# Second weights' products and squares between the matched columns of a graph layer's first softmax

## The diff under test

The products are no longer done ahead of the matching: two are done at every odd chunk (matched column) of the first 32. The largest value is replaced by a bound: ScalarE squares each row block between its own items and sums the squares, VectorE adds the 16 sums at chunk 40, and the scale is made in three parts at chunks 40, 46 and 52, with TensorE's two small steps after items 10 and 11. The scale takes four more small instructions, which turn a sum of squares into a power of two. ScalarE makes the first high piece after item 14 and the other three after the matching, and VectorE makes the low pieces after its matching, ahead of the wait for the gathers. Of the source columns 15 are gathered, so 64 are matched.

```diff
@@ -661,6 +661,9 @@
 class SecondWeights:
 
 
+    FIRST_SQUARE = 2
+    TOP_AT, TURN_AFTER, MIDDLE_AT, BROADCAST_AFTER, END_AT = 40, 10, 46, 11, 52
+    FIRST_HIGH = 14
 
     def __init__(self, nc, c, io, m):
         self.nc, self.c, self.io = nc, c, io
@@ -669,10 +672,12 @@
         self.flat = [t.rearrange("p k n -> p (k n)") for t in (c.w2h, c.w2l)]
         self.a2 = m.sb("a2", [128, 2, D])
         self.junk = c.w2l[:].rearrange("p k n -> p (k n)").bitcast(F32)[:, 0:2 * D].rearrange("p (n d) -> p n d", n=2)
+        self.squares = m.sb("squares", [128, KC])
         self.bank = m.ps("bank", [128, 512])
         self.scales = Scales(nc, c, m, self.bank[0:4, 128:256], self.bank[:, 16:20])
         self.w2_in = [m.sem(f"w2_in{k}") for k in range(KC)]
-        self.a_in, self.steps, self.hi, self.lo = (m.sem(n) for n in ("a_in", "steps", "hi", "lo"))
+        self.a_in, self.products, self.squared, self.steps, self.hi, self.lo = (m.sem(n) for n in (
+            "a_in", "products", "squared", "steps", "hi", "lo"))
 
     def sync(self, sp):
         for n, name in enumerate(("a2_src", "a2_dst")):
@@ -680,44 +685,74 @@
         for k in range(KC):
             sp.dma_start(self.w2[:, k, 0:D], self.io["W2"][128 * k:128 * k + 128, :]).then_inc(self.w2_in[k], 16)
 
-    def vector(self, dve):
+    def beside_vector(self, dve, j):
+
         nc, c = self.nc, self.c
-        ch = Chain(dve, self.steps)
-        ch.put(nc.vector.memset(self.w2[:, :, D + 2:W2C], 0.0))
-        dve.wait_ge(self.a_in, 32)
-        for k in range(KC):
+        if j == 0:
+            self.ch = Chain(dve, self.steps)
+            self.pc = Chain(dve, self.products)
+            self.pc.put(nc.vector.memset(self.w2[:, :, D + 2:W2C], 0.0))
+            dve.wait_ge(self.a_in, 32)
+        if j % 2 == 1 and j // 2 < KC:
+            k = j // 2
+            self.pc.wait()
             dve.wait_ge(self.w2_in[k], 16)
             for n in range(2):
-                ch.put(nc.vector.tensor_tensor_reduce(
+                self.pc.put(nc.vector.tensor_tensor_reduce(
                     out=self.junk[:, n], in0=self.w2[:, k, 0:D], in1=self.a2[:, n], scale=1.0, scalar=0.0,
                     op0=ALU.mult, op1=ALU.add, accum_out=self.w2[:, k, D + n:D + n + 1]))
-            ch.wait()
-        ch.link(nc.vector.tensor_reduce(c.top[:, 1:2], self.raw[:], AX.X, ALU.max, apply_absolute_value=True))
-        self.scales.vector(dve, ch)
+        if j == self.TOP_AT:
+            dve.wait_ge(self.squared, KC)
+            self.ch.link(nc.vector.tensor_reduce(c.top[:, 1:2], self.squares[:], AX.X, ALU.add))
+            self.scales.begin()
+        if j == self.MIDDLE_AT:
+            self.scales.middle(dve, self.ch)
+        if j == self.END_AT:
+            self.scales.end(dve, self.ch, squared=1)
+
+    def rest(self, dve):
+
+        nc, c, ch = self.nc, self.c, self.ch
+        self.pc.wait()
         for i, hi, lo, raw in part_pieces(*self.flat, self.raw[:]):
             dve.wait_ge(self.hi, i + 1)
             nc.vector.scalar_tensor_tensor(out=lo, in0=raw, scalar=c.scale[:, 1:2], in1=hi, op0=ALU.mult,
                                            op1=ALU.subtract).then_inc(self.lo, 1)
-
         ch.put(nc.vector.tensor_scalar(c.scale[:, 8:9], c.scale[:, 4:5], 1.0 / SX, None, ALU.mult))
         ch.put(nc.vector.tensor_scalar(c.scale[:, 9:10], c.scale[:, 4:5], 1.0 / SX, c.scale[:, 2:3], ALU.mult, ALU.mult))
         ch.put(nc.vector.tensor_scalar(c.scale[:, 10:11], c.scale[:, 2:3], -1.0, None, ALU.mult))
         ch.put(nc.vector.tensor_tensor(c.scale[:, 11:12], c.scale[:, 5:6], c.scale[:, 6:7], ALU.mult))
         ch.link(nc.vector.tensor_scalar(c.b1s[:], c.b1[:], c.scale[:, 2:3], None, ALU.mult))
 
-    def scalar(self, act):
+    def beside_scalar(self, act, i):
+
+        nc = self.nc
+        if i >= self.FIRST_SQUARE:
+            for k in range(2 * (i - self.FIRST_SQUARE), min(2 * (i - self.FIRST_SQUARE) + 2, KC)):
+                act.wait_ge(self.products, 2 * k + 3)
+                nc.scalar.activation(self.c.w2h[:, k], self.w2[:, k], ACT.Square, accum_out=self.squares[:, k:k + 1])\
+                    .then_inc(self.squared, 1)
+        if i == self.FIRST_HIGH:
+            self.high(act, 0)
+
+    def high(self, act, n):
         act.wait_ge(self.scales.scale_ready, 1)
-        for _, hi, _, raw in part_pieces(*self.flat, self.raw[:]):
-            self.nc.scalar.activation(hi, raw, ACT.Copy, scale=self.c.scale[:, 1:2]).then_inc(self.hi, 1)
-
-    def tensor(self, pe):
-        self.scales.tensor(pe)
+        for i, hi, _, raw in part_pieces(*self.flat, self.raw[:]):
+            if i == n:
+                self.nc.scalar.activation(hi, raw, ACT.Copy, scale=self.c.scale[:, 1:2]).then_inc(self.hi, 1)
+
+    def beside_tensor(self, pe, i):
+
+        if i == self.TURN_AFTER:
+            self.scales.turn(pe)
+        if i == self.BROADCAST_AFTER:
+            self.scales.broadcast(pe)
 
 
 
 LOWS = 128
 HIGHS = -(-N // LOWS)
-GATHERED = 19
+GATHERED = 15
 
 
 class Match:
@@ -799,7 +834,7 @@
         ch.link(nc.vector.tensor_tensor(self.left[:, 1], self.left[:, 0], self.tab[:, 1], ALU.subtract))
         nc.vector.tensor_copy(self.tab[:, 2], self.left[:, 1]).then_inc(self.tab_ready, 1)
 
-    def vector(self, dve):
+    def vector(self, dve, more=None):
         nc, of = self.nc, self.together
 
         def add(p):
@@ -813,6 +848,8 @@
 
         for j, (_, side, at, n) in enumerate(self.chunks):
             values, p = self.values[side], j // of
+            if more:
+                more.beside_vector(dve, j)
             dve.wait_ge(self.rows_done, j + 1)
             if p >= 2 and j % of == 0:
                 dve.wait_ge(self.sums, p - 1)
@@ -830,7 +867,7 @@
         add(len(self.chunks) // of - 1)
         dve.wait_ge(self.sums, len(self.chunks) // of)
 
-    def scalar(self, act):
+    def scalar(self, act, more=None):
         nc = self.nc
         act.wait_ge(self.highs_ready, 1)
 
@@ -849,6 +886,8 @@
             nc.scalar.activation(self.apart[:, i % 2, 0:n], self.spread[i % 2][:, 0:n], ACT.Abs, bias=self.minus[:])\
                 .then_inc(self.apart_ready, 1)
             one_hot(i)
+            if more:
+                more.beside_scalar(act, i)
 
     def turn(self, pe):
         c = self.c
@@ -862,7 +901,7 @@
                                c.ident[0:HIGHS, 0:HIGHS])
         ins.then_inc(self.tab_turned, 1)
 
-    def tensor(self, pe):
+    def tensor(self, pe, more=None):
         pe.wait_ge(self.lows_ready, 1)
         pe.wait_ge(self.tab_ready, 1)
 
@@ -891,6 +930,8 @@
             ins.then_inc(self.spread_done, 1)
             if i:
                 look(i - 1)
+                if more:
+                    more.beside_tensor(pe, i - 1)
         look(len(self.items) - 1)
 
 
@@ -995,9 +1036,9 @@
             dve.wait_ge(shut_turned, 1)
             ch.link(nc.vector.tensor_copy(shut_t[:], pe_t[0:H, 0:3, 0:EP]))
             match.prepare(dve, ch)
+            match.vector(dve, more)
             if more:
-                more.vector(dve)
-            match.vector(dve)
+                more.rest(dve)
             if H > 1:
                 dve.wait_ge(got_src, 16 * GATHERED)
                 dve.wait_ge(got_dst, 16 * EC)
@@ -1048,9 +1089,10 @@
 
         @block.scalar
         def _(act):
+            match.scalar(act, more)
             if more:
-                more.scalar(act)
-            match.scalar(act)
+                for n in range(1, PIECES):
+                    more.high(act, n)
             act.wait_ge(shifted, 1)
             nc.scalar.activation(ex[:], l[:], ACT.Exp).then_inc(exps, 1)
             act.wait_ge(shifted, 2)
@@ -1063,9 +1105,7 @@
                 ins = pe.transpose(pe_t[0:H, n, 0:EP], shut[:, n:n + 1].broadcast_to([EP, H]), c.ident[0:EP, 0:EP])
             ins.then_inc(shut_turned, 1)
             match.turn(pe)
-            if more:
-                more.tensor(pe)
-            match.tensor(pe)
+            match.tensor(pe, more)
             for n, (out, end, at) in enumerate(((a, EC - 1, 0), (b, 0, 2), (a, EC - 1, 0), (b, 0, 2))):
                 pe.wait_ge(edge_ready, H * (n + 1))
                 pe.transpose(pe_t[0:H, 3, 0:EP], out[:, :, end], c.ident[0:EP, 0:EP]).then_inc(turned, 1)
```

## The program it belongs to

```python
def _gat_layer(x, src, dst, W, a_src, a_dst, b, heads, d_out, concat):
    h = (x @ W).reshape(N, heads, d_out)
    as_n = jnp.einsum('nhd,hd->nh', h, a_src)
    ad_n = jnp.einsum('nhd,hd->nh', h, a_dst)
    e = jax.nn.leaky_relu(as_n[src] + ad_n[dst], NEG_SLOPE)
    e_max = jax.lax.stop_gradient(jax.ops.segment_max(e, dst, num_segments=N))
    ex = jnp.exp(e - e_max[dst])
    denom = jax.ops.segment_sum(ex, dst, num_segments=N)
    alpha = ex / (denom[dst] + 1e-16)
    ...

h = _gat_layer(x, src, dst, W1, a1_src, a1_dst, b1, HEADS, HID, True)     # 4 heads of 512
h = jax.nn.elu(h)
out = _gat_layer(h, src, dst, W2, a2_src, a2_dst, b2, 1, OUT_DIM, False)  # W2 is 2048 x 768
```

## Where the time went without the edit

| | |
|---|---|
| time, median of 3 | 3949.11 us (3943.14 to 3952.52) |
| profiled execution | 3951.36 us, span 3949.6 us |
| TensorE busy | 3571.4 us, 90% of the span |
| VectorE busy | 2411.8 us, 61% |
| ScalarE busy | 1569.9 us, 40% |
| GpSimd busy | 756.1 us, 19% |

### Profiler output for the unedited kernel

How to read it: one execution, slowest core, us unless ns; L and a number is a source line. 1 busy time by engine, 2 the same in 40 slices (tenths; PEclk the granted TensorE clock), 3 DMA queues, 4 the chain that set the end, 5 groups by cost and what they waited for, 6 DMA issues and landing times. The chain is left out here.

```text
span 3949.6 us, 68088 instructions
## 1 busy us (share of the span) xinstructions
PE 3571.4 (90%) x22134; PEld 2154.7 (55%) x22135; DVE 2411.8 (61%) x5450; ACT 1569.9 (40%) x2596; POOL 756.1 (19%) x1376
## 2 busy tenths in 40 slices
PE   6725499999999999999999999999999996488998
PEld 3511365665565566566556556656655654355665
DVE  7579665465556556555555654654555526699998
ACT  6412344344334434433433443443343325144444
POOL 1256310000000001000000000100000000367665
PEclk8868799999999999999999999999999998699999
DMA  9620111211111111121111111112111100488887
GB/s 245 157 80 4 59 38 40 58 37 44 48 42 46 43 46 50 39 58 37 45 48 41 47 41 42 56 38 59 38 44 48 50 16 11 116 234 241 230 232 215
DMA packets 146225, 302.61 MB, mean 77 GB/s; under 512 B 83695, under 2 KB 83774, under 8 KB 141710
## 3 DMA queue, kind: packets, MB, share of 16 engines
q1 hardware_dynamic: 117531, 205.18, 18.0%
q0 software_dynamic: 27168, 92.72, 8.8%
q10 hardware_dynamic: 1175, 0.07, 0.0%
HBM read 260.43 MB, written 93.94 MB: 90 GB/s over the span
## 5 line engine op out<-in xcount | busy, mean ns | idle before, releaser
L1666 PE MATMUL lay_pm<-w,lay_gh 128*128 128x512 f16 x2560 | 903.3, 378 | 0.0
L1632 PE MATMUL lay_pm<-lay_zh,w1h 128*128 128x500 f16 x1920 | 718.5, 374 | 3.8 <-issue 3.6
L1633 PE MATMUL lay_pm<-lay_zl,w1h 128*128 128x500 f16 x1920 | 718.4, 374 | 0.0
L1634 PE MATMUL lay_pm<-lay_zh,w1l 128*128 128x500 f16 x1920 | 718.4, 374 | 0.0
L1667 PE MATMUL lay_pm<-w,lay_gh 128*128 128x258 f16 x2560 | 699.5, 273 | 0.0
L1280 POOL DMA_INDIRECT lay_raw<-in_x_dram,lay_idx x190 | 195.9, 1031 | 2466.2 <-PE lay_pz L1598 1587.9
L1540 ACT ACTIVATE lay_ex<-lay_pm,b1c,scale 128x500 f32<-128x500 f32 x320 | 245.5, 767 | 809.3 <-PE lay_pm L1634 809.3
L1666 PE MATMUL lay_pm<-w,lay_gl 128*128 128x512 f16 x1280 | 483.9, 378 | 0.0
L1531 ACT ACTIVATE lay_rows_hi<-lay_raw,lay_bias,lay_scale 128x768 f16<-128x768 f32 x190 | 194.8, 1025 | 633.4 <-DMA lay_raw<-in_x_dram,lay_idx 633.4
L1439 DVE TENSOR_SCALAR lay_ex<-lay_ex,scale 128x500 f32<-128x500 f32 x320 | 153.7, 480 | 461.7 <-ACT lay_ex L1540 459.2
L1666 PEld LDWEIGHTS lay_pm<-w,lay_gh 128*128 128x128 f16 x2560 | 250.7, 98 | 281.4
(11 more groups left out here) (354 smaller groups left out, 5627.1 us busy)
## 6 DMA issues: line engine op xcount, KB each, us to landing
x<-in_x_dram SPq DMA_DIRECT2D x20, 1500.0 KB, 6.8
out_x<-x SPq DMA_DIRECT2D x100, 288.0 KB
out_own<-h SPq DMA_DIRECT2D x100, 288.0 KB
out_dram<-out_x SPq DMA_DIRECT2D x100, 288.0 KB
lgt_x<-in_x_dram SPq DMA_DIRECT2D x20, 1344.0 KB
h<-lay_h SPq DMA_DIRECT2D x80, 336.0 KB
w<-in_L_gnn_W_dram SPq DMA_DIRECT2D x6, 1024.0 KB, 19.7
sm_wraw<-in_L_gnn_W_dram SPq DMA_DIRECT2D x16, 384.0 KB, 10.3
```

The costliest lines, as they stand in the source:

```text
L1632: pe.matmul(o, c.w1h[:, d, cols], zh[:, d, h], start=(d == 0), stop=False)
L1633: pe.matmul(o, c.w1h[:, d, cols], zl[:, d, h], start=False, stop=False)
L1634: ins = pe.matmul(o, c.w1l[:, d, cols], zh[:, d, h], start=False, stop=(d == DC - 1))
L1666: pe.matmul(oa[:], x[:, k, nodes], wt[:, k, 0:512], **go)
```

## Forecast, written ahead of the run

GpSimd's gathers, 2 us behind VectorE, were taken to set the softmax stage's end; four fewer, with VectorE at 124 us, end it about 5.5 us earlier. 3949.1 - 5.5 gives 3943.6 us, range 3938 to 3950.

## Measured

The kernel now needs 0.96% more time.

| | before | after |
|---|---|---|
| time, median | 3946.12 us (3937.26 to 3952.52, 4 runs) | 3982.82 us (3976.90 to 3990.28, 4 runs) |
| ratio, 95% interval | | 1.0096 (1.0068 to 1.0123) |
| profiled execution: span | 3949.6 us | 3974.7 us |
| softmax stage, from its first instruction on VectorE to the sum of the gathered rows | 230.65 to 380.60: 149.95 us | 233.76 to 372.09: 138.33 us |
| layers' stage, first to last matmul with the second weights (L1667 before, L1707 after) | 535.6 to 3273.2: 2737.6 us | 528.6 to 3306.6: 2778.0 us |

The stage that was changed became 11.6 us shorter, and the stage behind it, whose code was not touched, 40.4 us longer. Together that is 28.8 us more.

The account below looks back on a forecast made before the run.

Parts of the forecast that it names:

- what follows the stage is unchanged: Everything behind the softmax stage: claimed to keep its time, so that only the stage's gain of about 5.5 us counts.
- The gathers stay the later strand: End of softmax stage: four fewer GpSimd gathers save 5.2 to 5.8 us; the last still lands after VectorE is ready, about 375.
- VectorE's long reduction: Largest-value reduction in the softmax stage: its 13.0 us go; gathers may land 1 to 2 us earlier if it slowed them.
- VectorE's share: VectorE from first product to the sum in the softmax stage: 129.3 us before, claimed 124 after, an end near 373.5.
- that of the products: VectorE's products, moved between matched columns: claimed to lose some overlap and gain waits, an estimated 3 us.
- The first column's way: First matched column's path through TensorE and ScalarE, no longer hidden: claimed to cost VectorE about 4 us.
- The way to the other side that was named: Matching cut up by products keeps TensorE's clock low; VectorE waits, later by several us: about 3954 us; slower given 0.11.

## Afterwards

### Why the prediction was wrong

**The step that failed is "what follows the stage is unchanged".** The prediction had the softmax stage about 5.5 us shorter and let the rest of the kernel stand, for 3943.6 us in 3938 to 3950. The change made the kernel 1% slower, 3982.82 us against 3946.12. The softmax stage did become shorter, by more than was forecast, and the layers' stage behind it, with the same code, became 40.4 us longer (2737.6 to 2778.0 us between its first and last matmul with the second weights). The forecast gain was off too: with those 40 us removed, by 16 tiny matmuls of no use ahead of TensorE's loop, the changed kernel took 3937.33 us, 10.4 less than the kernel before (3947.68), where 5.5 were forecast.

**The main cause is the place of TensorE's loop in its own program.** The four columns that are matched rather than gathered put 33 more TensorE instructions (16 matmuls, 16 weight loads and one wait) ahead of the loop over the 18 middle tiles of the layers. Its start then lies 8 instructions ahead of a place at which TensorE has to wait for its next instructions, in every pass but the first, until 2.8 to 3.6 us after the pass began: 17 waits, 35.7 us in all, 2.1 us each. In the kernel before 8 + 33 = 41 instructions lay between, at about 0.21 us for a weight load and a matmul some 4.3 us of work (an estimate), and the profile shows no wait there. This is shown by runs in both directions. The kernel before with nothing but 8 tiny matmuls ahead of the loop (32 instructions) took 3992.47 us, 1.0112 times its time (1.0095 to 1.0129), with the same 17 waits of TensorE at the same place of its program. The changed kernel with 16 tiny matmuls (64 instructions, which carry the loop's start past that place) took 3937.33 us against 3947.68, 0.9973 times (0.9963 to 0.9983), without them. And the kernel before with 4 tiny matmuls (16 instructions) had 25 instructions between and lost only about 9 us, 3958.26 against 3949.00.

That the place is a border between blocks of instructions is read from the traffic, not from a run made for it. The page's row of the instruction queue of the kernel after, with packets, MB and share:

```profile
q8 instruction: 216, 3.54, 0.4%
```

and of the changed kernel with 16 tiny matmuls:

```profile
q8 instruction: 200, 3.28, 0.4%
```

The times of the packets fit as well. From 906.4 to 910.4 us in the kernel after, a stretch with one of the waits in it, one packet of this queue moves:

```profile
q8 instruction: 1, 0.02, 1.7%
```

It starts at 906.69, 0.5 us after the pass began at 906.17, and ends at 907.77; TensorE goes on 1.5 us later, at 909.26. In all 17 passes with a wait such a packet ends 1.5 to 2.1 us after the pass began, and TensorE goes on 1.2 to 1.6 us after that end. The kernel before has the same packet, ending 1.4 to 2.1 us into each of these passes, but there the 4.3 us of work reach past it.

The Trainium skill, "Runtime: NRT & Kernel Launch", section "Instruction fetch mechanics", says that instructions come in 16 KiB blocks of 256 that are fetched ahead in sequence, and that a taken branch to a block that is not at hand costs a fetch. The size agrees with these 16.4 KB. The same section of the Trainium skill calls the crossing of a block's border mostly hidden. Here it is hidden in the kernel before and costs 2.1 us a pass in the kernel after: it depends on how much work lies between the start of the loop, to which TensorE jumps back, and the border. Why the packet starts only when the pass has begun, and what passes in the 1.2 to 1.6 us behind it, stays open.

**The gathers stay the later strand: wrong.** VectorE's work and GpSimd's gathers meet at one sum, and the prediction had the gathers arrive last, 5 to 6 us earlier than before because four of them go, and 1 to 2 us more if VectorE's long reduction had slowed gathers. In the kernel after they are done early; this is the last one:

```profile
362.73 3.04 POOL L1006 DMA_INDIRECT sm_gdst<-logit,dsts  x1 [0.30 <-issue]
```

GpSimd is done with it at 365.77, and VectorE comes to the sum at 372.09, 6.3 us later (in the kernel before the sum began 1.5 us after the last gather's end). Gathers had been slowed before, though by the products and not by the reduction. The timeline of GpSimd in the kernel before, 268 to 296 us, has the border between the last products and the reduction, which ran from 274.75 to 287.77, and at its end the first low piece of the weights:

```profile
274.00 1.57 POOL L965 DMA_INDIRECT sm_gdst<-logit,dsts  x1 [0.30 <-issue]
275.88 1.00 POOL L965 DMA_INDIRECT sm_gdst<-logit,dsts  x1 [0.30 <-issue]
...
295.39 3.40 POOL L965 DMA_INDIRECT sm_gdst<-logit,dsts  x1 [0.31 <-issue]
```

A gather takes 1.57 us beside products back to back, 1.00 beside the reduction, 3.40 beside low pieces. With the products set apart by matched columns the mean of a source gather fell from 1.329 to 1.038 us, and all gathers together from 116.0 us for 98 to 100.8 for 94. Of these 15.2 us the four gathers that went are only 4 to 5, at 1.0 to 1.3 us each. The Trainium skill, "SBUF — State Buffer", section "SBUF: two separate sides", states that a VectorE operation with two SBUF inputs, against a GpSimd operation that reads SBUF, can hold the port pair that the two share for its whole length. The trace agrees: the products (1.57 us a gather) and the low pieces (3.40) read two SBUF tiles, the reduction (1.00) one.

**VectorE's share: the forecast length came out by luck.** The prediction gave VectorE 124 us from the products' start to the sum, and from the memset just ahead of its first column it took 372.09 - 247.70 = 124.4. Two errors cancel in that. The prediction had taken 249.32 as the first product of the kernel before, which was only the first row of the stretch of the timeline that it used. The first product is earlier, as the timeline of 243 to 250 us shows:

```profile
244.51 0.09 DVE L686 MEMSET sm_wraw<- 128x32 f32 x1
244.68 0.96 DVE L691 CUSTOM_DVE_ANT_0 w<-sm_wraw,sm_a 128x768 f32<-128x768 f32 x1
```

So from the same memset VectorE had taken 378.65 - 244.51 = 134.1 us and not 129.3. It saved 9.7 us where the forecast had 5.3, and with the 1.95 us that it no longer waits for the last gather the stage saved 11.6. The mis-sized term is that of the products, which were to lose 3 us by being moved: 32 of them had taken 0.94 us each from start to start (244.68 to 274.75), and between the columns two take 1.76, 0.88 each, so that they gained about 2. The first column's way cost 3.69 us (4 forecast).

**The way to the other side that was named did not happen either.** It was that matching cut up by products keeps TensorE at its low clock, so that VectorE waits several us for matched rows. TensorE did run at a granted clock of 0.50 to 0.59 of full speed from 240 to 320 us, which is its level of 1.2 GHz with short rises, but VectorE's waits for matched rows came to 5.3 us in all, 3.69 of them at the start. None of the slow-down lies in the stage that was changed.

### What to carry to other kernels

Instructions that are added or taken away ahead of a long loop move its start within the blocks in which an engine's instructions are fetched. TensorE's loop here, whose passes each fetched 10 blocks anew, paid about 2 us in nearly every pass when it started 8 or 9 instructions ahead of a border. Look for waits on "issue" at one line, about as many as the loop has passes, and try a few dozen harmless instructions ahead of the loop before a change is judged: here they turned +1% into -0.3%. When a stage's own gain and the total disagree, compare the stages one by one, first to last instruction, the untouched ones too.

### What the runs showed of the hardware that was not expected

The cost is steep in the distance: with 41 instructions between the loop's start and the border it is nothing, with 25 about 9 us over 18 passes, with 8 or 9 about 40 to 43 us. A float32 matmul of 4 columns left two matmul records and two weight loads in the trace. And a gather of GpSimd stretched from 1.0 to 3.0 to 3.8 us while VectorE wrote the low pieces.
